# Relative attention: far value added in PSUM, maxima subtracted on GpSimd and ScalarE, waits per bank

### What is the reference?

```python
content = jnp.einsum('bhik,bhjk->bhij', q, k) / scale
offsets = jnp.clip(idx[None, :] - idx[:, None], -w, w) + w          # w = 128
rp = jnp.einsum('bhik,rk->bhir', q, Wr) + br
pos = jnp.take_along_axis(rp, jnp.broadcast_to(offsets, (b, h, s, s)), axis=-1)
attn = jax.nn.softmax(content + pos, axis=-1)
out = jnp.einsum('bhij,bhjk->bhik', attn, v)
```

### Which lines change?

The far additions go to the scores in PSUM, after the scores are there, two per pair; each maximum waits for its own. GpSimd subtracts the maxima of three heads and ScalarE that of the fourth, with VectorE's subtraction gone; GpSimd's difference is turned round, so that every exponential has the factor -1. The second T waits bank by bank.

```diff
                 def shift(n):          # gpsimd
-                    pool.wait_ge(max_done, 4 * n + 2)
-                    pool.tensor_tensor(t[:, n % 4, 0:2], t[:, n % 4, 0:2], bc(mx[:, n % 4, 0:2], T), ALU.subtract
+                    pool.wait_ge(max_done, 4 * n + 3)
+                    pool.tensor_tensor(t[:, n % 4, 0:3], bc(mx[:, n % 4, 0:3], T), t[:, n % 4, 0:3], ALU.subtract
                                        ).then_inc(shifted_p, 1)
...
                         if what == "S":          # tensor, room
-                            pe.wait_ge(max_done, 4 * u + 2 * half + 2)
+                            pe.wait_ge(max_done, 4 * u + 2 * half + (1 if kind == "T" else 2))
...
                         pe.wait_ge(shifted_a, n + 1)          # tensor, turned
-                        pe.wait_ge(shifted_v, n + 1)
+                    x = ring["T", n, pair]
                     for e in range(2):
+                        if e and x >= RING and ring_order[x - RING][0] == "S":
+                            _, u, half = ring_order[x - RING]
+                            pe.wait_ge(max_done, 4 * u + 2 * half + 2)
                         for j in range(TILES):
...
-                                  scale=-1.0 if pair else 1.0          # scalar, probabilities
+                                  scale=-1.0
...
                 def shift(n):          # scalar
-                    a_.wait_ge(max_done, 4 * n + 3)
-                    a_.activation(t[:, n % 4, 2], t[:, n % 4, 2], ACT.Identity, bias=mx[:, n % 4, 2:3], scale=-1.0
+                    a_.wait_ge(max_done, 4 * n + 4)
+                    a_.activation(t[:, n % 4, 3], t[:, n % 4, 3], ACT.Identity, bias=mx[:, n % 4, 3:4], scale=-1.0
...
                 def highest(n, pair):          # vector
                     it = n % 4
+                    ps = psR[ring["S", n, pair] % RING]
+                    v.wait_ge(scores_ready, 2 * n + pair + 1)
+                    if it < TILES - 1:
+                        v.wait_ge(rel_taken, 2 * n + pair + 1)
+                        for e in range(2):
+                            right = ps[:, e, (it + 1) * 128:(it + 2) * 128]
+                            v.scalar_tensor_tensor(out=right, in0=later[:],
+                                                   scalar=rp[:, n % 4, 2 * pair + e, COLS - 1:COLS],
+                                                   in1=right, op0=ALU.mult, op1=ALU.add).then_inc(far_added, 1)
                     if pair == 0:
                         v.wait_ge(pos_in[it], 16 * (n // 4 + 1))
-                        if it < TILES - 1:
-                            for g in range(4):
-                                right = pos[:, it, g, (it + 1) * 128:(it + 2) * 128]
-                                v.scalar_tensor_tensor(out=right, in0=later[:], scalar=rp[:, n % 4, g, COLS - 1:COLS],
-                                                       in1=right, op0=ALU.mult, op1=ALU.add).then_inc(far_added, 1)
                         if n >= 4:
                             v.wait_ge(turned_ready, 2 * (n - 3))
-                    v.wait_ge(scores_ready, 2 * n + pair + 1)
-                    if it < TILES - 1:
-                        v.wait_ge(far_added, fixes(n) + 2 * pair + 2)
                     for e in range(2):
                         g = 2 * pair + e
-                        v.tensor_tensor_reduce(out=t[:, n % 4, g], in0=psR[ring["S", n, pair] % RING][:, e], in1=pos[:, it, g],
+                        if it < TILES - 1:
+                            v.wait_ge(far_added, fixes(n) + g + 1)
+                        v.tensor_tensor_reduce(out=t[:, n % 4, g], in0=ps[:, e], in1=pos[:, it, g],
...
-                def shift(n):          # vector
-
-                    v.wait_ge(max_done, 4 * n + 4)
-                    v.tensor_scalar(t[:, n % 4, 3], t[:, n % 4, 3], mx[:, n % 4, 3:4], -1.0, ALU.subtract, ALU.mult
-                                    ).then_inc(shifted_v, 1)
-
...
                         highest(n + LEAD, 1)
-                        shift(n + LEAD)
```

More of the change, by code:

```diff
@@ L3104, in relative_attention @@
         shifted_p = st.sem("shifted_p")
-        shifted_v = st.sem("shifted_v")
         shifted_a = st.sem("shifted_a")
```

### Where does the old version spend its time?

How to read it: one execution, slowest core, us unless ns; L and a number is a source line. 1 busy time by engine, 2 the same in 40 slices (tenths; PEclk the granted TensorE clock), 3 DMA queues, 4 the chain that set the end, 5 groups by cost and what they waited for, 6 DMA issues and landing times. The chain is left out here.

```text
span 4883.3 us, 77274 instructions
## 1 busy us (share of the span) xinstructions
PE 3326.2 (68%) x26270; PEld 2149.3 (44%) x26270; DVE 2630.9 (54%) x6667; ACT 1789.5 (37%) x3485; POOL 1932.4 (40%) x2130
## 2 busy tenths in 40 slices
PE   7915989997938753999984865355446644888655
PEld 4913666665825641343432654352245431222334
DVE  4525888885415663544442656343337424777661
ACT  1704766772622221544441213141023112566411
POOL 4855555553753443433321445440153331111114
PEclk9957999997968875999996977576567556999765
DMA  4537888883440041222213022330143332111234
GB/s 149 85 69 210 272 263 269 263 266 128 95 90 5 13 139 57 61 60 66 62 36 89 7 80 83 119 61 18 39 114 80 94 81 81 57 61 57 60 84 92
DMA packets 478911, 490.18 MB, mean 100 GB/s; under 512 B 48294, under 2 KB 436332, under 8 KB 476204
## 3 DMA queue, kind: packets, MB, share of 16 engines
q1 hardware_dynamic: 399980, 407.81, 27.6%
q0 software_dynamic: 75104, 71.31, 8.1%
q10 hardware_dynamic: 3456, 6.29, 0.3%
HBM read 304.13 MB, written 211.44 MB: 106 GB/s over the span
## 5 line engine op out<-in xcount | busy, mean ns | idle before, releaser
L3281 POOL TENSOR_TENSOR a_t<-a_t,a_mx 128x1024 f32<-128x1024 f32 x128 | 242.5, 1894 | 323.8 <-DVE a_mx L3573 323.5
L1704 DVE TENSOR_REDUCE a_mx<-a_psR 128x2 f32<-128x1024 f32 x256 | 300.9, 1218 | 97.9 <-PE a_psR L1543 86.6
L3573 DVE CUSTOM_DVE_ANT_0 a_t<-a_psR,a_pos 128x512 f32<-128x512 f32 x512 | 322.2, 683 | 43.2 <-PE a_psR L3362 32.9
L1635 ACT ACTIVATE a_pT<-a_psR 128x1024 f32<-128x1024 f32 x256 | 260.9, 1024 | 218.8 <-PE a_psR L1561 215.1
L3465 ACT ACTIVATE a_pT<-a_psR 128x1024 f32<-128x1024 f32 x256 | 254.2, 1023 | 141.1 <-PE a_psR L3389 140.8
L3389 PE MATMUL a_psR<-a_ident,a_t 128*128 128x128 f32 x2048 | 271.8, 283 | 43.8 <-DVE a_mx L3573 42.7
L3389 PEld LDWEIGHTS a_psR<-a_ident,a_t 128*128 128x128 f32 x2048 | 227.7, 144 | 94.8 <-DVE a_mx L3573 56.4
L4347 POOL DMA_INDIRECT X<-m_ys,m_xi x156 | 245.3, 1573 | 54.6 <-issue 45.3
L1230 DVE TENSOR_REDUCE a_mx<-a_psR 128x1 f32<-128x512 f32 (+1 forms) x256 | 147.4, 618 | 171.5 <-PE a_psR L1012 171.0
L938 POOL TENSOR_SCALAR_AFFINE_SELECT a_pT<-a_pT 128x256 f32<-128x256 f32 (+1 forms) x192 | 104.8, 546 | 339.1 <-ACT a_pT L1117 338.0
L1117 ACT ACTIVATE a_pT<-a_psR 128x384 f32<-128x384 f32 (+1 forms) x384 | 181.1, 524 | 113.2 <-PE a_psR L1032 97.6
(11 more groups left out here) (551 smaller groups left out, 9112.1 us busy)
## 6 DMA issues: line engine op xcount, KB each, us to landing
PR<-a_rp SPq DMA_DIRECT2D x128, 512.0 KB, 5.3
a_pos<-PR SPq DMA_DIRECT2D x64, 768.0 KB, 6.5
a_pos<-PR SPq DMA_DIRECT2D x64, 512.0 KB, 5.7
a_spreadi<-INV SPq DMA_DIRECT2D x32, 512.0 KB, 8.3
XS<-in_XS_fill_dram SPq DMA_DIRECT2D x6, 2574.0 KB, 12.7
m_xs<-XS SPq DMA_DIRECT2D x24, 528.0 KB, 5.3
r_wgu<-in_L_wgu_dram SPq DMA_DIRECT2D x64, 192.0 KB, 2.5
XR<-in_XR_fill_dram SPq DMA_DIRECT2D x2, 5070.0 KB, 19.3
```

Of the source, the lines that this page charges most:

```text
L1635: a_.activation(pT[:, n % PTB, 2 * pair:2 * pair + 2], psR[x % RING][:], ACT.Exp).then_inc(exp_done, 1)
L1704: v.tensor_reduce(mx[:, u // 4 % 2, u % 4, 2 * pair:2 * pair + 2], psR[x % RING][:], AX.X, ALU.max, negate=True).then_inc(max_done, 1)
L3281: pool.tensor_tensor(t[:, n % 4, 0:2], t[:, n % 4, 0:2], bc(mx[:, n % 4, 0:2], T), ALU.subtract).then_inc(shifted_p, 1)
L3573: v.tensor_tensor_reduce(out=t[:, n % 4, g], in0=psR[ring["S", n, pair] % RING][:, e], in1=pos[:, it, g], scale=1.0, scalar=-3e38, op0=ALU ...
```

### What were the times without the change?

| | before |
|---|---|
| median of 3 runs | 4884.37 us (4877.7 to 4892.31) |
| profiled execution, own time | 4885.34 us |
| its span | 4883.3 us |
| PE busy in the span | 3326.2 us (68%) |
| DVE busy in the span | 2630.9 us (54%) |
| ACT busy in the span | 1789.5 us (37%) |
| POOL busy in the span | 1932.4 us (40%) |
| POOL's subtractions, line 3281 | first at 417.4 us, last at 1109.5 us |

### Did it help?

Change in run time: -0.72%.

| | before | after |
|---|---|---|
| median, us | 4884.37 (9 runs, 4877.7 to 4903.04) | 4849.69 (9 runs, 4837.5 to 4873.43) |
| ratio to before | 1 | 0.9928, 95% interval 0.9911 to 0.9945 |
| profiled execution, own time (span) | 4885.34 (4883.3) | 4837.5 (4835.9) |
| first to last GpSimd subtraction (127 units) | 692.1 us | 655.8 us |

The change saves 0.72%, 34.7 us by the medians; in the two profiles the stage is 36.3 us shorter.

A forecast was written before the change was run, and what follows sets the result against it. TensorE was nearest to its limit (125 of 140 us busy), losing time chiefly at transposes waiting for VectorE's maxima. About 38 of 42.7 us removed, 10 returned, near 28 saved: 4884 becomes 4856 us, range 4832 to 4882.

The forecast's parts named there:

- the transposes' wait for maxima: In the relative attention stage, TensorE's second transposes wait 42.7 us on 43 occasions for VectorE's maxima; about 38 us removed.
- the bias products: TensorE's next bias product needs the last bank; its wait, 4.9 us, should grow to about 15 us, returning 10 us.
- The change takes the 1.01 us subtraction from VectorE: In VectorE's in-order queue, a 1,010 ns subtraction helps make the maxima late; the change takes it away.
- the three removals: Subtraction off VectorE, far additions not waiting for the DMA, buffer freed one bank earlier; about 38 of 42.7 us removed.
- Lets the far additions start without the DMA: In VectorE's queue, four far additions first wait for the position DMA, 35.8 us idle; the change lets them start without it.
- Frees the buffer one bank earlier: The second transposes need the first score pair's PSUM buffer; it comes free one bank, one 684 ns maximum, earlier.
- GpSimd's subtraction should become about 2.84 us: On GpSimd, the 1,894 ns subtraction grows some 0.95 us per unit; busy time goes from 74 to about 98 of 140 us.
- Hidden: GpSimd's longer subtraction, some 0.95 us more per unit, was expected hidden, its result being needed more than a unit later.
- The chain of four additions and four maxima: On VectorE between scores and bias products: 3.9 us for both pairs, against some 3.8 us TensorE spends until needing the last bank.

### Why was the prediction right, and where its steps failed?

The prediction said 4856 us (4832 to 4882), faster because TensorE would wait less for VectorE's maxima. The kernel took 4849.69 us, a ratio of 0.9928. The place was right: the transposes' wait for maxima fell from 42.7 to 15.6 us, against a forecast of about 4.7. But the reasons were weighed wrongly, and two terms of the sum missed in opposite directions: 27.1 us of that wait went and not 38, and the bias products gave back 3.6 us where 10 were to be lost. That TensorE's time without work fell by 26.1 us, close to the 28 forecast, is in part luck.

**The main cause is that the far additions moved to PSUM, together with the wait per bank: with these two parts, and VectorE's subtraction kept, the ratio is 0.9945, that is 0.55 of the 0.72%.** GpSimd's subtraction holds a VectorE instruction whose inputs are all in SBUF until it ends. In the kernel before, the held one was VectorE's own subtraction, 1,010 ns on the mean; all 128 ended 0.27 to 0.30 us behind GpSimd's. With the additions in PSUM, two of them take up part of that hold, and the same subtraction takes 627 ns. That the shorter queue is what brings the gain is argued from these traces, not tested by itself.

The additions are also the part without which the change loses. With all else changed and only the additions left in SBUF, the kernel is 0.76% slower than before instead of 0.72% faster: with VectorE's subtraction gone, GpSimd's holds them instead. One addition took 2.44 us there, ending 0.14 us behind GpSimd's instruction, and the mean was 819 ns against 350. With the additions in PSUM, all four combinations are faster than before, the additions alone only just (0.9981). The wait per bank is the next part: without it the ratio is 0.9971.

| subtraction moved | additions in PSUM | wait per bank | ratio (95%) |
|---|---|---|---|
| no | no | no | 1 (the kernel before) |
| yes | no | no | 1.0131 (1.0110 to 1.0151) |
| yes | no | yes | 1.0076 (1.0055 to 1.0096) |
| no | no | yes | 0.9989 (0.9977 to 1.0001) |
| no | yes | no | 0.9981 (0.9963 to 0.9999) |
| yes | yes | no | 0.9971 (0.9956 to 0.9985) |
| no | yes | yes | 0.9945 (0.9926 to 0.9964) |
| yes | yes | yes | 0.9928 (0.9911 to 0.9945) |

**"The change takes the 1.01 us subtraction from VectorE"** was the longest of the three removals, and it failed. With VectorE's subtraction put back the kernel kept 0.55 of the 0.72%; the rest, 0.17%, is not clear of zero. Much of the 1.01 us was a wait for GpSimd's own subtraction: in the traces it ends at the same distance behind GpSimd's, whether it lasts 1.05 or 0.49 us. Moved alone, the subtraction makes the kernel 1.3% slower.

**"Lets the far additions start without the DMA"** failed as a gain: with the additions in PSUM but behind that DMA again, the ratio is 0.9927. That run brings back the order and only 3.0 us of the wait in the running stage; but with VectorE's subtraction put back, VectorE waited 31.1 us for the DMA in the stage, 37.9 us before, and the kernel was 0.55% faster.

**"Frees the buffer one bank earlier"** held. The sum gave it no term of its own; taking it out of the changed kernel costs 0.43%, the difference of 0.9971 and 0.9928. By itself it gives 0.9989, not clear of zero; why it pays only beside the additions in PSUM, or beside the moved subtraction (1.0131 to 1.0076), is not settled.

**"GpSimd's subtraction should become about 2.84 us"** held (2.75 us), and the result is in time: no wait for it shows in the trace. "Hidden" failed: the longer instruction holds VectorE. The residual's addition, two inputs in SBUF, went from 321 to 1,834 ns mean over the stage, 48 us of VectorE's time in 32 instructions. What that costs the kernel was not tried.

**The wait of the bias products, forecast to grow to 15 us,** fell from 4.9 to 1.3 us. The chain of four additions and four maxima was estimated at 3.9 us (the mean durations of the kernel before, 409 and 684 ns, would make it 4.4); in the changed kernel's trace its first addition starts at 790.00 us and the last maximum's readout ends at 793.58, so 3.6 us, less than the 3.8 us that the forecast gave TensorE until it needs the bank.

**Left out altogether:** the clock. In the two profiles the stage's mean grant rose from 0.97 to 0.99, and the same matmuls took 10.2 us less busy time; with the 26.1 us of time without work that makes the 36.3 us saved in the stage, where 28 were forecast. It is not a settled part of the gain: the changed kernel's profiled execution is the fastest of its nine, 12.2 us under the median, and in the run with the additions in PSUM but behind the DMA, at the same ratio (0.9927), the stage took 667.0 us, at 0.97, with TensorE busy 616.6 us, 2.7 less than before.

### What carries over to other kernels?

A short VectorE instruction that shows a long or uneven time beside GpSimd's work is to be read as a wait: compare its end with the end of GpSimd's instruction before counting its duration as work that can be moved. Before giving GpSimd more to do, list VectorE's instructions with all inputs in SBUF that run beside it; each can be stretched to GpSimd's end, and in these runs an input in PSUM took it out of that. When one held instruction is moved away, look which one stands behind it: here the far additions were next. Freeing a ring buffer bank by bank paid 0.36 to 0.55% in three of four settings here and 0.11%, not clear of zero, in the fourth, so its worth depends on what else is changed and is to be tried again with it.

### What did the runs show of the hardware?

VectorE's held instruction counts as busy from its start. In the changed kernel's timeline the residual's addition, 0.29 us when it is free, shows it once more:

```profile
877.69 1.64 DVE L3607 TENSOR_TENSOR a_xo<-a_o,a_xt 128x128 f32<-128x128 f32 x1 [0.23 <-DVE a_o L3600]
...
876.43 2.75 POOL L3280 TENSOR_TENSOR a_t<-a_mx,a_t 128x1536 f32<-128x1536 f32 x1 [0.40 <-DVE a_mx L3578]
```

It ends at 879.33 us, 0.15 us behind GpSimd's end at 879.18. Of the 32, 28 start during GpSimd's subtraction and end 0.14 to 0.16 us behind it; the other four take 0.29 us. The maxima, one input in PSUM and one in SBUF, are not held: 683 ns mean before, 685 after, with GpSimd's instruction half as long again.

The Trainium skill, "SBUF — State Buffer", section "SBUF: two separate sides", says that VectorE and GpSimd share a port pair under an exclusive lock for a whole instruction, which VectorE takes for two SBUF inputs or in a two-port mode. The trace agrees: the held additions and subtractions end 0.14 to 0.30 us behind GpSimd's, and in the changed kernel the additions with an input in PSUM stay between 341 and 358 ns.
